# The last loads and stores of a graph attention and mixture-of-experts kernel, in another order in SP's queue

## What was changed

Behind the tile loop, SP's program loaded chunk 6 and stored chunk 5, loaded chunk 7 and stored chunk 6, loaded chunk 8 and stored chunk 7, and stored chunk 8. Now it loads chunks 6, 7 and 8, and stores chunks 5, 6, 7 and 8 behind them. The waits of each load and of each store are the same as before, and so are the other engines' programs.

```diff
             for c in range(6, CHUNKS):
                 load_results(c)
-                store(c - 1)
-            store(CHUNKS - 1)
+            for c in range(5, CHUNKS):
+                store(c)
             sp.wait_ge(out_done, 16 * (CHUNKS + 1))
```

## The computation

```python
x = x + gnn(layernorm(x), adj, W, a)      # attention over the neighbours, then elu
t = layernorm(x)
top_probs, top_idx = top_k(softmax(t @ gate_w + gate_b), 2)
top_probs = top_probs / sum(top_probs)
hidden = silu(t @ w1[e]) * (t @ w2[e])    # for each expert e
out[e] = hidden @ w3[e]
x = x + sum over the two chosen experts of top_probs * out[e]
```

## The kernel as it stood

| what | before |
|---|---|
| median of the timed runs | 386.92 us |
| the profiled execution's own time | 389.23 us |
| its span | 387.5 us |
| TensorE busy | 357.4 us (92%) |
| VectorE busy | 329.5 us (85%) |
| loads of results, median from issue to landing | 5.9 us |
| scatters of results, median from issue to landing | 2.4 us |
| HBM traffic, mean over the span | 145 GB/s |

### Profiler output for the unedited kernel

One profiled execution on the slowest core, in us unless ns is written; L12 is line 12 of the kernel. 1 busy time (PEld: TensorE's weight loads), 2 busy tenths in 40 slices (PEclk: granted clock), 3 DMA queues, 4 the chain that ended last, 5 costly groups with the idle time before them and its releaser, 6 DMA issues.

```text
span 387.5 us, 11475 instructions
## 1 busy us (share of the span) xinstructions
PE 357.4 (92%) x2518; PEld 296.4 (76%) x2518; DVE 329.5 (85%) x1725; ACT 264.6 (68%) x842; POOL 263.8 (68%) x287
## 2 busy tenths in 40 slices
PE   6899999999999879899999999999999999999960
PEld 2587877788787755688788888888888888878850
DVE  4999999999998973699788888788885999989895
ACT  2599989999899773355555555656567778777740
POOL 2005777777777777777777777777777777777670
PEclk9999999999999995899999999999999999999995
DMA  7972363553222355447544333333349357475956
GB/s 211 305 202 67 124 186 114 165 160 109 81 82 84 109 158 125 113 109 140 119 108 116 101 98 105 90 105 93 102 123 383 106 156 236 136 226 152 303 163 196
DMA packets 69426, 56.77 MB, mean 147 GB/s; under 512 B 9091, under 2 KB 62979, under 8 KB 69363
## 3 DMA queue, kind: packets, MB, share of 16 engines
q1 hardware_dynamic: 60690, 38.09, 37.7%
q0 software_dynamic: 8672, 17.97, 13.5%
HBM read 32.73 MB, written 23.29 MB: 145 GB/s over the span
## 4 chain that ended last, share of the span: by engine, by line
PE 50%; DMA 4%; DVE 3%; SPq 3%; issue 2%; ACT 2%; POOL 1%; POOLq 0%; DVEq 0%; ACTq 0%
PE bank L759 23%; PE bank L728 15%; PE bank L750 7%; PE bank L740 4%; DMA rows<-dispatched_rows 3%; SPq L394 2%; PE bank L664 1%; DMA work<-expert_results 1%; DMA expert_results<-y,dest 1%; POOL expert_results L554 1%; ACT silu L967 0%; DVE hid L1352 0%; PE bank L648 0%; DVE x_all L1339 0%; DVE xT_lo L1373 0%
## 5 line engine op out<-in xcount | busy, mean ns | idle before, releaser
L543 POOL DMA_INDIRECT dispatched_rows<-x_all,pos x128 | 123.5, 965 | 68.0 <-issue 38.4
L554 POOL DMA_INDIRECT expert_results<-y,dest x143 | 138.0, 965 | 44.8 <-issue 31.1
L759 PE MATMUL bank<-w_split,xT_hi 128*128 x286 | 126.1, 441 | 0.3 <-DVE xT_lo L1373 0.3
L967 ACT ACTIVATE silu<-bank,rows 128x256 f32<-128x256 f32 x143 | 67.7, 474 | 72.9 <-PE bank L759 70.7
L1352 DVE SCALAR_TENSOR_TENSOR hid<-bank,rows,silu 128x256 f32<-128x256 f32 x143 | 69.1, 483 | 34.4 <-ACT silu L967 31.4
L728 PE MATMUL bank<-w3s,hidT 128*128 x572 | 89.0, 278 | 1.3 <-DVE end_i L1575 1.3
L728 PEld LDWEIGHTS bank<-w3s,hidT 128*128 128x128 f32 x572 | 75.0, 191 | 16.5 <-issue 4.8
L759 PEld LDWEIGHTS bank<-w_split,xT_hi 128*128 128x128 f32 x286 | 54.9, 192 | 7.1 <-issue 0.5
L759 PE MATMUL bank<-w_split,xT_lo 128*128 x143 | 56.8, 397 | 0.0
L750 PE MATMUL bank<-ident,hid 128*128 128x128 f32 x286 | 54.9, 274 | 0.0
L981 ACT ACTIVATE y<-bank 128x128 f32<-128x128 f32 x143 | 39.7, 278 | 6.7 <-PE bank L728 5.9
(11 more groups left out here) (157 smaller groups left out, 635.3 us busy)
## 6 DMA issues: line engine op xcount, KB each, us to landing
rows<-dispatched_rows SPq DMA_DIRECT2D x143, 65.5 KB
work<-expert_results SPq DMA_DIRECT2D x14, 512.0 KB, 5.9
x_all<-in_x SPq DMA_DIRECT2D x16, 256.0 KB, 4.6
work<-in_adj SPq DMA_DIRECT2D x16, 256.0 KB, 3.3
w_raw<-in_L_ffn_w SPq DMA_DIRECT2D x32, 128.0 KB, 3.1
out<-x_all SPq DMA_DIRECT2D x7, 512.0 KB
expert_results<-y,dest POOLq DMA_INDIRECT x143, 2.4
w3s<-in_L_ffn_w SPq DMA_DIRECT2D x16, 128.0 KB
```

The source lines that it names most:

```text
L543: nc.gpsimd.indirect_dma_start(out=rows_dram, out_offset=bass.IndirectOffsetOnAxis(ap=pos[:, g, k, q:q + 1].bitcast(U32), axis=0), in_=x_a ...
L554: nc.gpsimd.indirect_dma_start(out=result_dram, out_offset=bass.IndirectOffsetOnAxis(ap=dest[:, n:n + 1].bitcast(U32), axis=0), in_=y_at(n ...
L759: last = nc.tensor.matmul(mlp_ps[n % 2][:, :], rows_part[:, n % 2, :], w[:, w_part:w_part + 2 * H], start=(k == 0), stop=(k == 2))
L967: nc.scalar.activation(silu[:, n % 2, :], mlp_ps[n % 2][:, 0:H], ACT.Silu, scale=rows_at(n, RSTD, RSTD + 1)).then_inc(silu_done, 1)
```

## Measured

The kernel needs nearly the same time, 0.34% more.

The changed kernel took 388.93 us (median of nine runs, 387.96 to 389.47), the kernel before, on the same chip, 387.34 us. The ratio is 1.0034, with a 95% interval of 1.0020 to 1.0048: about 1.3 us slower (the two medians lie 1.6 us apart). The forecast was 387.8 us within 386.5 to 389.5; it was built on 386.92 us, the median of the three runs of the kernel before that were known then.

A forecast was written before the change was run, and what follows sets the result against it. Store bandwidth was to bound the end: 1.57 MB in 5.5 us to 387.8, plus 0.4 us completion, gives 388.2 against 387.5. That loss, +0.7 to +1 us, on 386.92 us gave 387.8 us, range 386.5 to 389.5.

The forecast's parts named there:

- TensorE was forecast to set the pace: Tile loop: TensorE sets the pace up to about 376 us; the change acts behind its last matmuls.
- Moving the loads of chunk 7 forward: Behind the last matmuls: chunk 7's loads go out some 5 us earlier, which alone ends nothing.
- Taking the stores away from the last scatter and from chunk 8's loads: Tail: 0.4 us less for the scatter and 0.4 us less from 379.71 to 382.38 us.
- the path: Chain through SP's queue, DMA engines and VectorE; its last addition would end near 384.4 instead of 385.2 us.
- The backlog of stores: End of kernel: 1.05 MB of stores join the last 0.52 MB; 1.57 MB take 5.5 us, to 387.8 us.
- The limit named: End of kernel: store bandwidth becomes the limit instead of the last addition.
- the rate assumed: Stores at the end: about 285 GB/s with full DMA engines, from 264 GB/s at a busy share of 0.92.
- the 0.4 us estimated for completion: After the last stores' bytes: about 0.4 us for completion, from 387.8 to 388.2 us.
- The loss: Whole kernel: the earlier loads are given back, +0.7 to +1 us; chance of slower 0.25, within half a per cent 0.70.
- The mis-sized term: End of the kernel before, taken as 387.5 us, against which the predicted end of 388.2 us was set.
- The base of the forecast: Time of the kernel before, 386.92 us, median of three runs, on which the forecast of 387.8 us was built.
- The strongest way to a large loss: Stores at the end run at 210 GB/s, 7.5 us instead of 5.5; the kernel takes 389.8 us.

## Looking back

### Why the prediction was right, and the term that was off

The main cause of the measured outcome (388.93 us, 1.3 us or 0.34% slower, interval 0.20% to 0.48%) is the rate at which the DMA engines could move the bytes left at the end, most of them stores. The change put the stores of chunks 5 and 6, 1.05 MB that used to move while SP waited for the last scatter, behind the loads of chunk 8. Those loads, these stores and the last three (chunk 7 and the two halves of chunk 8), 2.1 MB, then kept the DMA engines full at about 0.3 MB a microsecond until about 386.5 us, and the kernel ended 4.2 us behind the last addition instead of 2.3 us (both traces of the kernel before). The numbers that show it: with these two stores left out, the same order took 386.64 us against 387.45 for the kernel before; with one of the two put off 386.97 against 387.44 (0.9986); with both, which is the whole change, 1.0034; with a third store put off as well 390.61 against 387.44 (1.0075). The last step is 1.6 us for 0.52 MB.

Point by point:

- TensorE was forecast to set the pace up to about 376 us. That held at most for the trace that the forecast was made from, where TensorE ended 2.2 us ahead of the issue of the last scatter. In the seven other traces it ended 2.7 to 6.7 us ahead, and GpSimd, with 1.3 us a scatter, set when the last scatter was issued. The change acts behind that, so the sum wasn't touched.
- Moving the loads of chunk 7 forward was forecast to end nothing. That held. With it alone the kernel took 387.15 us against 387.44, ratio 0.9998 (0.9983 to 1.0012).
- Taking the stores away from the last scatter and from chunk 8's loads was forecast to save 0.4 us twice. The last scatter landed 2.23 us behind its issue, against 3.10 and 2.81 us in two traces of the kernel before. From the issue of chunk 8's loads to the first addition on them it took 2.09 us, against 2.67 and 2.21. So the path was shorter by 0.7 to 1.5 us together, and the last addition ended 7.4 us behind the issue of the last scatter, against 8.7 and 8.1 us. That the stores' absence saved it isn't shown: in the trace of the kernel with chunk 7's loads alone moved forward, both stores ahead of chunk 8's loads, the two stretches took 2.23 and 2.12 us too. There TensorE had ended early and so the stores had too; moving chunk 7's loads away from the last scatter and the stores' place aren't told apart.
- The backlog of stores was forecast to give that back and to end the kernel 11.7 us behind the issue of the last scatter (388.2 - 376.5). Measured: 11.6 us. The limit named was the right one and the rate assumed, 285 GB/s, was close (289 to 312 GB/s from 382 to 386 us). That the sum came out within 0.1 us is partly luck, since three terms missed and cancelled: chunk 8's loads were through 6.3 us behind the issue of the last scatter instead of 5.8; the stores still left then took 4.5 us instead of 5.5, since 0.27 of the 1.57 MB had moved beside the loads already; and between the last byte and the end of the span lay 0.8 us instead of the 0.4 us estimated for completion.
- The loss was forecast at +0.7 to +1 us and came out at 1.3 us (1.6 us between the medians). The mis-sized term is what the end was compared with. The forecast took 387.5 us, a tail of 11.0 us, from the one trace of the kernel before. That execution had run for 389.23 us, longer than all timed ones; its TensorE ended at 374.3 us, and its stores and chunk 7's loads came late. A second trace, of an execution of 387.69 us, shows TensorE's end at 372.7 us and a tail of 10.3 us; 11.6 - 10.3 is 1.3 us. The base of the forecast was off as well: 387.8 us is the median of three runs, 386.92 us, plus the loss, and nine runs put the kernel before at 387.34 us. That makes 0.4 of the 1.1 us between forecast and measured time.
- The strongest way to a large loss, stores at 210 GB/s and a kernel of 389.8 us, did not come. (Its sum leaves out the 0.4 us for completion.) The 210 GB/s were those of a single microsecond of the kernel before, at a busy share of 0.91, in which no packet of a scatter moved, only SP's own queue; the microseconds on either side of it moved 291 and 369 GB/s. Full of stores, the engines moved 289 GB/s in the changed kernel.

A rival was not in the forecast and had to be ruled out: that SP's own issues, stretched to 1.34 us, made the last store late. With the two late stores issued by ScalarE, the last store went out 0.4 us behind the last addition instead of 1.8 us, and the kernel took 389.05 us against 387.44 (1.0039), no better than the whole change. The Trainium skill's page "DMA: Bandwidth & Descriptors", section "Issuing engines are not separate DMA queues", says that transfers started by different engines share the same 16 DMA engines and interleave, and that a second issuing engine saves only issue time. This run agrees: the last store was issued 1.4 us sooner behind the last addition, and no time was saved.

What stays open is the size of the tail of a single execution. In its trace the kernel with chunk 7's loads moved alone had a tail of 9.5 us, 0.8 us shorter than in the second trace of the kernel before, while the timed ratio of 0.9998 allows a gain of at most 0.66 us. One or two traces of each can't settle that, so the agreement of the tails' difference with the timed 1.3 us is weaker evidence than the timed runs with none, one, two and three stores put off.

### What to carry to other kernels

Behind its last matmuls this kernel ended with the later of two things: the chain of dependent loads, additions and last store, or the bytes still to be moved at the DMA engines' rate. A finished result is best stored while the queue would otherwise wait for something else; before moving loads ahead of stores, add up the bytes that are then left behind the last wait, and compare them with the chain (here 1.57 MB, the last loads included, fitted beside it, 2.1 MB didn't). And before a forecast is built on a trace, compare the profiled execution's own time with the timed ones, and count tails from an event, not from the start.

### What the hardware showed that was not expected

The issue of a store on SP took 0.37 to 0.43 us in the kernel before, and three issues in a row took 1.23 to 1.34 us in the changed kernel. Size doesn't explain it: the long ones were stores of 0.26 and 0.13 MB, and 0.52 MB had gone out in 0.39 us. Nor do full DMA engines: with two stores moved to ScalarE's queue, SP's issues took 0.39 and 0.37 us at busy shares of 1.11 and 1.03. The long issues came shortly after much had gone into SP's own queue: 1.6 MB within 2.9 us in the changed kernel, and in the kernel before 0.8 MB within 1.1 us, where the issue of a piece of chunk 7's loads took 1.10 us. What exactly counts is open. It was a symptom here, and taking it away gained nothing.

The last scatter's issue hardly followed TensorE. Over eight traces TensorE's last matmul ended between 368.6 and 374.3 us, but the last scatter was issued between 375.2 and 376.5 us. In the changed kernel the last 13 scatters show why:

```profile
L554 POOL DMA_INDIRECT expert_results<-y,dest x13 | 13.0, 1001 | 4.0 <-issue 3.4 <-ACT y L981 0.6
```

GpSimd was busy 1.0 us with each, 0.3 us more went between two of them, and only 0.6 us in all was spent waiting for results. So near the end GpSimd's pace of about 1.3 us a scatter, not TensorE, set when the last results left, and with them chunk 8's loads. The first trace of the kernel before is the exception: there GpSimd spent 3.3 us waiting for results over its last 13 scatters, and TensorE ended only 2.2 us ahead of the last one. No run here tried to change that pace.
